# Order of score pieces, expert rows and first scatters in an attention and mixture-of-experts kernel

**Profiler page.** The page is one execution under the profiler, slowest core; times in us unless marked ns, Lnnn a source line. Parts: engine busy times, 40 slices in busy tenths (PEclk is TensorE's granted clock), DMA queues, the critical chain, the costliest instruction groups (busy, mean ns, idle before and its releaser), DMA issues.

```text
span 248.6 us, 9364 instructions
## 1 busy us (share of the span) xinstructions
PE 231.1 (93%) x3248; PEld 188.5 (76%) x3248; DVE 171.7 (69%) x709; ACT 170.2 (68%) x331; POOL 179.6 (72%) x188
## 2 busy tenths in 40 slices
PE   6899999999789999999999999679999999999993
PEld 2676776777557777777777777468999999999992
DVE  5893555986476688788687588968876555655561
ACT  2489878778735797797797685548676665666540
POOL 5677459557595998998997899864787776554455
PEclk9999999999958999999999999999999999999998
DMA  5788999999991000000000000286874689776310
GB/s 137 214 257 264 366 358 359 359 358 355 355 323 52 15 11 26 13 15 24 13 13 23 13 24 24 49 247 161 262 229 139 157 281 290 211 200 177 113 36 9
DMA packets 31710, 40.61 MB, mean 163 GB/s; under 512 B 3586, under 2 KB 24484, under 8 KB 31664
## 3 DMA queue, kind: packets, MB, share of 16 engines
q1 hardware_dynamic: 29392, 35.76, 46.7%
q0 software_dynamic: 2272, 4.25, 5.0%
HBM read 17.98 MB, written 22.48 MB: 163 GB/s over the span
## 4 chain that ended last, share of the span: by engine, by line
PE 76%; POOL 9%; ACT 7%; issue 4%; DVE 3%; DMA 1%; ACTq 0%; POOLq 0%
PE sc L1269 31%; PE av L1269 24%; PE p L1269 17%; ACT scores L499 6%; POOL scores L664 5%; PE p L1272 3%; POOL expert_rows L690 2%; DVE xn L798 1%; DMA rows<-in_L_attn_hidden_states 1%; POOL out L729 1%; POOL rstd L671 1%; POOL rstd L679 0%; ACT xw L603 0%; ACT hT L616 0%; DVE stats L786 0%
## 5 line engine op out<-in xcount | busy, mean ns | idle before, releaser
L499 ACT ACTIVATE scores<-sc 128x1792 f32<-128x1792 f32 (+1 forms) x48 | 76.5, 1593 | 29.0 <-PE sc L1269 28.0
L664 POOL TENSOR_TENSOR scores<-scores,causal 128x768 f32<-128x768 f32 (+1 forms) x48 | 78.5, 1643 | 19.3 <-ACT scores L499 19.0
L1269 PEld LDWEIGHTS sc<-q_sb,k_sb 32*128 32x128 f32 x1024 | 41.4, 187 | 20.8 <-ACT scores L499 13.6
L1269 PE MATMUL sc<-q_sb,k_sb 32*128 32x128 f32 (+3 forms) x1024 | 53.2, 332 | 3.4 <-ACT scores L499 2.2
L729 POOL DMA_INDIRECT out<-y_sb,xr x39 | 38.3, 982 | 24.0 <-DVE y_sb L1209 18.8
L616 ACT ACTIVATE hT<-sc,b_sb 128x128 f32<-128x128 f32 x92 | 28.1, 365 | 27.8 <-PE sc L1269 27.5
L690 POOL DMA_INDIRECT expert_rows<-rows,slot_i x32 | 32.7, 1021 | 13.2 <-issue 9.1
L1269 PE MATMUL av<-scores,v_ext 128*32 128x256 f32 (+3 forms) x1024 | 40.0, 308 | 1.8 <-POOL scores L664 1.5
L1269 PE MATMUL sc<-xwT,w_t 128*128 128x128 f32 x312 | 41.4, 276 | 0.0
L1269 PEld LDWEIGHTS sc<-xwT,w_t 128*128 128x128 f32 x312 | 38.0, 192 | 0.0
L1269 PEld LDWEIGHTS av<-scores,v_ext 128*32 128x32 f32 x1024 | 26.1, 112 | 13.0 <-issue 5.4
(11 more groups left out here) (197 smaller groups left out, 333.4 us busy)
## 6 DMA issues: line engine op xcount, KB each, us to landing
expert_rows<-pad_rows SPq DMA_DIRECT2D x11, 1572.0 KB, 19.0
w_t<-in_L_ffn_w SPq DMA_DIRECT2D x39, 256.0 KB, 3.2
xr<-expert_rows SPq DMA_DIRECT2D x39, 65.5 KB, 2.7
rows<-in_L_attn_hidden_states SPq DMA_DIRECT2D x16, 128.0 KB, 2.8
out<-y_sb,xr POOLq DMA_INDIRECT x39, 3.4
b_sb<-in_L_ffn_b SPq DMA_DIRECT2D x1, 512.0 KB, 5.5
expert_rows<-rows,slot_i POOLq DMA_INDIRECT x32, 2.5
wk_sb<-in_L_attn_Wk SPq DMA_DIRECT2D x1, 128.0 KB, 2.5
```

The lines of the kernel that those rows point to most:

```text
L499: nc.scalar.activation(unit(b, u)[:, :, :], sc[:, :, 0:WIDTH[u]], ACT.Square, scale=Q_SCALE).then_inc(squared, 1)
L664: nc.gpsimd.tensor_tensor(own, own, not_after(own), ALU.mult).then_inc(masked, 1)
L1269: return nc.tensor.matmul(o, lhsT=l, rhs=r, start=start, stop=stop)
```

**Timings so far.**

| what | value |
|---|---|
| median of three runs | 250.3 us (249.79 to 251.19) |
| profiled execution | 250.37 us, span 248.6 us |
| TensorE busy, share of the span | 231.1 us, 93% |
| ScalarE, VectorE, GpSimd busy | 170.2, 171.7, 179.6 us |
| chain that ended last, TensorE's share | 76% (GpSimd 9%, ScalarE 7%) |
| ScalarE's 92 expert activations (L616) | 28.1 us busy, 27.8 us idle before them, 27.5 of it ended by TensorE |

**Task.**

```python
x = x + attn(_layernorm(x), Wq, Wk, Wv, Wo)
x = x + ffn(_layernorm(x), gate_w, gate_b, w1, b1, w2, b2)

# attn, over chunks of 64 tokens, 16 heads of 16 features, 8 values each
A = jnp.einsum('bhcf,bhsf->bhcs', qi, ki) ** 2 * mask
o = (inter_o + A @ vi) / (inter_z + A.sum(-1) + EPS)   # inter_*: the same squares over earlier chunks
# ffn
scores = softmax(x @ gate_w + gate_b); topk_s, topk_i = top_k(scores, 2)
for i in range(n_exp):
    wi = wf[:, i:i + 1]                                # the token's gate for expert i
    y = relu(xf * wi @ w1[i] + b1[i]) @ w2[i] + b2[i]
    out = jnp.where(wi > 0, y, out)                    # the last chosen expert stays
```

**Patch.** In each unit of scores the pieces are now issued widest first, so that the piece of 64 columns comes last. The turn of the expert rows of tile t + 2 is issued behind `go_down` of tile t - 2. In the one period in which the first sequence is scattered (`send == 0`), GpSimd takes the norm's root and the middle mask first, and then issues both scatters; all other periods keep their order.

```diff
@@ GpSimd, in the loop over PERIODS
                 mask(core, 0)
-                if send is not None:
+                spaced = send is not None and send > 0
+                if spaced:
                     scatter(send, [0])
                 if logits is not None:
                     norm2_root(logits)
-                else:
+                if logits is None or not spaced:
                     mask(core, 1)
-                if send is not None:
+                if spaced:
                     behind_scores(core, 2)
                     scatter(send, [1])
-                if logits is not None:
-                    mask(core, 1)
+                    if logits is not None:
+                        mask(core, 1)
+                elif send is not None:
+                    scatter(send)
                 mask(core, 2)
@@ TensorE, score(b, u)
-                for g, c, lo, hi, at in pieces(u):
+
+                for g, c, lo, hi, at in sorted(pieces(u), key=lambda piece: piece[2] - piece[3]):
@@ TensorE, the loop over the expert tiles
                 if t == 1:
                     project_o(Z)
-                if t + 2 < TILES:
-                    transpose_xw(t + 2)
                 if t == 4:
                     prefix(LAST - 1)
                 if t >= LAG:
                     go_down(t - LAG, e[t - LAG])
+                if t + 2 < TILES:
+                    transpose_xw(t + 2)
                 if t == 7:
                     prefix(LAST)
```

**After the run.** Run time went down by 3.2%.

| | before | after |
|---|---|---|
| median | 250.49 us (10 runs, 248.46 to 251.21) | 242.13 us (9 runs, 240.83 to 243.10) |
| ratio after to before | | 0.9675, 95% interval 0.9643 to 0.9707 |
| profiled execution, span | 250.37 us, 248.6 us | 242.41 us, 240.6 us |

What follows compares the result with a forecast made beforehand. Behind the first periods TensorE was taken to bound the time, except in one period where GpSimd stalled. 250.3 - 6.0 (stall and clock) - 0.3 (reordered scores) = 244.0 us, range 242.3 to 246.0.

Steps and rivals of the forecast that it cites:

- Where most of the time was lost: Three periods from 49.47 to 82.67 us: the stall and the clock behind it cost 6.0 us, nearly all coming back.
- Nothing later takes it: After the three long periods: no later stage takes back the regained 6.0 us, as the transfers have ended by then.
- What GpSimd waited for: At the first scatter: GpSimd does nothing for 4.11 us because the scatter needs the first fillings of the expert rows.
- The root's place: Second norm's root, behind the first scatter, starts at 66.26 us; moved into the wait, it should be done by 62.
- The clock: TensorE after its 2.88 us wait: granted clock averages 0.50 from 70 to 75 us, counted in the 6.0 us cost.
- The two changes on TensorE: Reordered scores and turned rows behind the second products: 0.3 us in all from the scores, no change from the turn.
- Widest piece first: Units of scores: columns and loads stay the same; perhaps 0.01 us for each of 48 units, 0.3 us in all.
- The turn behind the second products: Expert tiles: ScalarE copies about 0.5 us later in some, but idled 27.8 us before its expert activations; no change expected.
- The way to the other side: Later turn makes TensorE wait 0.2 us in each of 39 expert tiles, 7.8 us, ending at 251.8; slower: chance 0.03.

**Why the prediction was right in its direction and wrong in a cause and two sizes.**

The kernel became faster by 8.1 us (242.13 against 250.49 us, ratio 0.9675, interval 0.9643 to 0.9707), against a forecast of 244.0 us. The main cause is a wait of GpSimd in front of the first scatter, 4.11 us before and 0.18 us after, which the change took away by reordering GpSimd's program: not a wait for data, but, as far as the traces show, for its next instructions.

**Where most of the time was lost: right.** The forecast read 6.0 us from three long periods: GpSimd stood 4.11 us in front of the first scatter, the norm's root stood behind it, VectorE waited for the root, and TensorE waited 2.88 us for VectorE and then worked at half clock. After the change the three periods take 26.85 us instead of 33.20, and TensorE starts the key product at 66.14 us instead of 69.56. GpSimd's part alone gave a ratio of 0.9835, about 4.1 us (interval 2.4 to 5.8), and put on top of the two changes on TensorE about 5 us. The 6.0 us were expected whole; the times show 4 to 5.

**"Nothing later takes it": wrong.** With only the root moved, the three periods took 27.59 us, so 5.6 us came back; but the stretch from the first to the last expert tile took 76.58 us instead of 74.69. TensorE waited 1.40 us for the first expert rows there, and its clock fell to half once more (0.50 from 161 to 165 us). With GpSimd's whole part that stretch took 75.81 us and with the four fills 75.49, so 0.8 to 1.9 us were lost again, in one trace each. That accounts for part of the gap between the 6.0 us of the trace and the times. Why the tiles take longer when the stage begins earlier was not tested. In the whole change TensorE waited 0.81 us for the w1 of the seventh tile, against 0.49 us with GpSimd's part undone.

**What GpSimd waited for: wrong.** The step that failed is "GpSimd reaches the first scatter, which needs the first fillings of the expert rows". The profile had named no such releaser; it said "issue". The two fillings it needs were issued by 21.5 us, and no transfer of these rows took over 20.2 us, so they had landed by 42 us; the scatter stood until 64.64. Four runs agree. With only the root moved, the scatter, with the same waits, went at 61.20 us. With four useless one-column fills far ahead of it, and no order changed, it went at 61.01 us with 0.18 us of idle time, and the kernel took 245.41 us (ratio 0.984), as much gain as with the whole GpSimd part. With the other fillings held back, the DMA queues nearly empty and GpSimd's program unchanged, the wait fell to 1.12 us. With only the middle mask moved it was gone too. In the trace a packet of instructions that lay at the time of the stall lies some 40 us earlier once the four fills are in. So GpSimd most likely waited for instructions that came through DMA engines which the fillings kept busy (about 356 GB/s). That the packet is GpSimd's is inferred: the view doesn't name the engine. Why it is asked for early in one program and late in another was not found.

The Trainium skill, "Advanced Engine Details and Errata", section "ISA Cache", says that an engine's instruction store has only two lines, of 16 KB each. That four small instructions took the wait away agrees with a store filled in blocks; no run here shows the store itself. The profile of the kernel before has 0.16 MB in 19 packets on queue 14, about 8 KB each, two of them at the wait; how they make up a line isn't shown.

**The root's place: not what counted.** The forecast brought the time back because the root would no longer stand behind a wait of fixed end. The wait itself went. With the root left behind the scatter and the wait gone by the four fills, three periods took 27.17 us, as undisturbed ones do (27.16). Where the middle mask and the scatter both stood ahead of the root, TensorE waited 0.75 us. No run kept the long wait and took the root ahead of it, so what the root's place is worth against that wait is not shown.

**The clock: right.** The half clock (0.50 from 70 to 75 us) was charged to the idle stretch. With nine products put into it the clock stayed at 1.00 and the kernel became 1.8 us faster (ratio 0.9927, interval 0.9892 to 0.9962) though GpSimd still stood 4.27 us. The Trainium skill, "TensorE: Matmul & The Clock Gate", section "HAM oscillation — how this bites in real kernels", tells of the same course, a wait for data that sends TensorE back to the low clock; the trace agrees (1.2 GHz from 69.1 to 75.9 us; it fell within the 2.88 us without a product that ended at 69.56).

**The two changes on TensorE: mis-sized.** They were put at 0.3 us together and are worth 3.0 us (the changed kernel without GpSimd's part: 247.21 us, ratio 0.9878, interval 0.9839 to 0.9917). This is what carried the time below the forecast range, while the 6.0 us came short. Alone the two measured 0.8 and 0.7 us; that they give twice as much together is not explained, and may be noise.

- *Widest piece first* was put at 0.01 us for each of 48 units. A unit of 448 columns with the same 24 loads takes 1.10 us instead of 1.16, and two of them stand on the chain in each period, which shrinks by 0.10 us; over nine periods of the attention that is 0.9 us. Alone it measured 0.8 us (ratio 0.9967, interval 0.9934 to 1.0001).
- *The turn behind the second products* was put at nothing, because ScalarE idled 27.8 us before its expert work. That idle time was an average. In every second early tile ScalarE freed the bank of the turn just when TensorE wanted it, and TensorE then issued its next loads late. The kernel before, timeline:

```profile
188.46 0.28 ACT L598 COPY xwT<-p 128x128 f32<-128x128 f32 x1
...
188.91 0.27 PE L1272 MATMUL p<-ident,xw 128*128 128x128 f32 x1
...
189.31 0.97 PEld L1269 LDWEIGHTS p<-w_sb,hT 128*128 128x128 f32 x8 [0.33 <-issue]
```

In the page, the group of those loads had 1.5 us of such idle time before and 0.3 after:

```profile
L1269 PEld LDWEIGHTS p<-w_sb,hT 128*128 128x128 f32 x152 | 18.4, 192 | 1.8 <-issue 1.5
```

```profile
L1272 PEld LDWEIGHTS p<-w_sb,hT 128*128 128x128 f32 x152 | 18.5, 192 | 0.3 <-issue 0.3
```

Eight early tiles take 15.47 to 15.70 us in the three traces with the turn behind, and 16.98 to 17.29 in the others. Some of it is given back by the wait for the seventh tile's w1. Alone it measured 0.7 us, with an interval that reaches over 1 (0.9932 to 1.0009); the traces carry this point, the times don't. The reason given here, a late release, is read from the rows and was not tested by itself.

**The way to the other side**, that the later turn would make TensorE wait in every expert tile, didn't come: the late tiles stay 1.90 us apart.

**What to carry to other kernels.**

Idle time in front of an instruction whose releaser is "issue" is not to be given to the semaphores in that line: look whether they were long satisfied, and whether the DMA view shows instruction packets there. A few useless instructions ahead of the place test it cheaply; if the wait moves or goes, a gain from a reordering near it is not a gain of the order, and the next edit may bring it back. An engine's idle time summed over a stage doesn't say that it is never late: look at the tiles one by one before a hand-over is called free.

**What the runs showed of the hardware.**

GpSimd stood 1.12 us in front of one scatter with the DMA engines nearly idle (6 GB/s) and 4.1 to 4.4 us with them full (about 356 GB/s), read here as waits for its next instructions. Within a stretch of 2.88 us without products TensorE's clock fell, and it stayed at half for about 6.8 us (mean 0.52, 0.50, 0.50 and 0.78 in the four stretches of 2 us from 69 us); with nine bf16 products in it the clock didn't fall. A scores unit of 448 columns, with the same 24 loads, took 1.10 us with its pieces at 256, 128 and 64 columns and 1.16 with them at 256, 64 and 128.
